# The edge stage of a graph-attention kernel: edge lists held in SBUF, one-hot matrices transposed on TensorE, weights summed as row columns

### What is the reference?

```python
for h in range(Ws.shape[0]):
    Wx = x @ Ws[h] + Wb[h]
    s = Wx[v_tgt] @ a_w[h, :d] + Wx[v_src] @ a_w[h, d:] + a_b[h]
    s = jax.nn.leaky_relu(s, negative_slope=0.2)
    alpha = _segment_softmax(s, v_tgt, n)
    outs.append(jax.ops.segment_sum(alpha[:, None] * Wx[v_src], v_tgt, num_segments=n))
return jnp.stack(outs, axis=1).reshape(n, -1)
```

### Which lines change?

The edge lists of all groups are loaded into SBUF in the first stage, and the broadcast targets and the node numbers are loaded no more. VectorE builds only the edge-by-node one-hots, as F32; TensorE transposes them in batches of four, and ScalarE copies the batches out. Both are done two groups ahead. The exponentials are written over the scores in columns 512 to 519 of the gathered rows, so that one row holds the weighted features and the weights; TensorE sums it in two halves of 260 columns. GpSimd waits once for a group's buffer in place of once for each tile. The last 32 edges become a fourteenth tile of the twelfth group. The loops over groups are written out.

The core of the diff (removed lines only where they say what goes):

```diff
...
+        onehot_T = sb("onehot_T", [P, TM * P], F32R)
...
+        psN = [[bank[2 * b + h][:, 0:HALF] for h in range(2)] for b in range(2)]
+        psS = [bank[4], bank[5]]
+        psT = [bank[6], bank[7]]
...
+        AHEAD = 2
+        WEAVE = 6
+        TURNS = (6, 8, 9, 10)
+        SCORES = 12
...
-                    sp.dma_start(target[b][0:ne, 0:nt],
-                                 dst[bass.ds(at, ne * nt)].rearrange("(p t) -> p t", t=nt)).then_inc(loaded[b], 16)
-                    sp.dma_start(targets_row[b][:, 0:ne * nt],
-                                 dst[bass.ds(at, ne * nt)].partition_broadcast(P)).then_inc(loaded[b], 16)
-                    sp.dma_start(source[b][0:ne, 0:nt],
-                                 src[bass.ds(at, ne * nt)].rearrange("(p t) -> p t", t=nt)).then_inc(loaded[b], 16)
-                    sp.dma_start(window[b][:, :], window_table[bass.ds(base, P), :]).then_inc(loaded[b], 16)
-                    sp.dma_start(nodes[b][:, :],
-                                 node_numbers[0, bass.ds(base, P)].partition_broadcast(P)).then_inc(loaded[b], 16)
...
+                def body(p):
+                    for g in range(NG):
+                        base = sp.value_load(bases[0:1, bass.ds(group(p, g), 1)], min_val=0, max_val=NP - 1)
+                        sp.wait_ge(windows_split, group(p, g) + 1)
+                        sp.dma_start(window[g % SETS][:, :], window_table[bass.ds(base, P), :]).then_inc(window_loaded[g % SETS], 16)
+
+                every_pass(sp, body)
...
+                def gather(p, g):
+                    pool.wait_ge(summed, group(p, g) + 1)
+                    pool.sem_inc(carrier, 1)
+                    for t in range(tiles(g)):
+                        col = g * TG + t
                         nc.gpsimd.indirect_dma_start(
+                            G[g % SETS][:, t, :], None, source_table,
+                            bass.IndirectOffsetOnAxis(ap=edge_source[:, col:col + 1], axis=0)).then_inc(gathered[g % SETS], 16)
+
+                def add(p, g):
+                    base = pool.value_load(bases[0:1, bass.ds(group(p, g), 1)], min_val=0, max_val=NP - 1)
+                    pool.wait_ge(flushed, group(p, g) + 3)
+                    pool.wait_ge(added, 16 * (group(p, g) + 2))
+                    nc.gpsimd.dma_start(sums[bass.ds(base, P), :], flush[g % 2][:, :],
                                         accum_op=ALU.add).then_inc(added, 16)
...
+                def body(p):
+                    for g in range(NG):
+                        gather(p, g)
+                        if g >= AHEAD:
+                            add(p, g - AHEAD)
+                    for g in range(NG - AHEAD, NG):
+                        add(p, g)
+
+                nc.gpsimd.iota(positions[:, :], [[1, P]], 0, 0, allow_small_or_imprecise_dtypes=True).then_inc(positions_ready, 1)
+                rounds = every_pass(pool, body)
+                pool.wait_ge(added, 16 * (rounds * NG + 2))
...
-                    nc.vector.tensor_scalar(
-                        onehot_T[b][:, 0:nt * ne].rearrange("n (t p) -> n t p", t=nt),
-                        targets_row[b][:, 0:nt * ne].rearrange("n (p t) -> n t p", t=nt),
-                        window[b][:, 2 * H:2 * H + 1], None, ALU.is_equal).then_inc(onehots_ready, 1)
...
+                def weigh(g, t0, t1):
                     for t in range(t0, t1):
+                        rows = G[g % SETS][:, t, 0:D].rearrange("p (h d) -> p h d", h=H)
                         nc.vector.tensor_tensor(
                             rows, rows,
+                            G[g % SETS][:, t, D:ROW].rearrange("p (h o) -> p h o", o=1).broadcast_to([P, H, DH]),
+                            ALU.mult).then_inc(weighted, 1)
+
+                def body(p):
+                    for g in range(AHEAD):
+                        early(p, g)
+                    for g in range(NG):
+                        logits(p, g)
+                        dve.wait_ge(weights_ready, group(p, g) + 1)
+                        weigh(g, 0, WEAVE)
+                        if g + AHEAD < NG:
+                            early(p, g + AHEAD)
+                        weigh(g, WEAVE, tiles(g))
+
+                every_pass(dve, body)
...
+                def read_out(p, g):
+                    act.wait_ge(summed, group(p, g) + 1 + SETS)
+                    act.wait_ge(added, 16 * (group(p, g) + 1))
+                    nc.scalar.activation(flush[g % 2][:, 0:HALF], psN[g % 2][0], ACT.Copy)
+                    nc.scalar.activation(flush[g % 2][:, HALF:ROW], psN[g % 2][1], ACT.Copy).then_inc(flushed, 1)
+
+                def copy_turned(p, g):
+                    act.wait_ge(scored, group(p, g) + 1)
+                    for i in range(NB):
+                        t0, t1 = i * BATCH, min((i + 1) * BATCH, tiles(g))
+                        act.wait_ge(turned, NB * group(p, g) + i + 1)
+                        nc.scalar.activation(onehot_T[:, t0 * P:t1 * P], psT[i % 2][:, 0:(t1 - t0) * P], ACT.Copy).then_inc(copied, 1)
+
+                def body(p):
+                    for g in range(AHEAD):
+                        copy_turned(p, g)
+                    for g in range(NG):
+                        exponentials(p, g)
+                        if g > 0:
+                            read_out(p, g - 1)
+                        if g + AHEAD < NG:
+                            copy_turned(p, g + AHEAD)
+                    read_out(p, NG - 1)
+
+                every_pass(act, body)
...
-                        nc.tensor.matmul(psN[b][:, :], onehot[b][0:ne, t, :].bitcast(F32), G[b][0:ne, t, 0:D],
-                                         start=(t == 0), stop=(t == nt - 1))
-                        nc.tensor.matmul(psD[b], onehot[b][0:ne, t, :],
-                                         weight_parts[b][0:ne, t, :, :].rearrange("p i h -> p (i h)"),
-                                         start=(t == 0), stop=(t == nt - 1)).then_inc(summed[b], 1)
...
+                def turn(p, g, i):
+                    if i == 0:
+                        pe.wait_ge(onehots_ready, group(p, g) + 1)
+                    pe.wait_ge(copied, NB * group(p, g) + i + 1)
+                    for t in range(i * BATCH, min((i + 1) * BATCH, tiles(g))):
+                        at = (t - i * BATCH) * P
+                        last = nc.tensor.transpose(psT[i % 2][:, at:at + P], onehot[g % SETS][:, t, :], ident[:, :])
+                    last.then_inc(turned, 1)
+
+                def score(p, g):
+                    pe.wait_ge(copied, NB * group(p, g) + NB + 2)
+                    pe.wait_ge(logits_ready, group(p, g) + 1)
+                    for t in range(tiles(g)):
+                        last = nc.tensor.matmul(psS[g % 2][:, t * 4 * H:(t + 1) * 4 * H], onehot_T[:, t * P:(t + 1) * P],
+                                                window_parts[g % SETS][:, :, :].rearrange("p i s -> p (i s)"), start=True, stop=True)
                     last.then_inc(scored, 1)
 
+                def body(p):
+                    for g in range(AHEAD):
+                        for i in range(NB):
+                            turn(p, g, i)
+                        score(p, g)
+                    for g in range(NG):
+                        pe.wait_ge(flushed, group(p, g) + 1)
+                        for t in range(tiles(g)):
+                            pe.wait_ge(weighted, p * TILES + g * TG + t + 1)
+                            for h in range(2):
+                                last = nc.tensor.matmul(psN[g % 2][h], onehot[g % SETS][:, t, :],
+                                                        G[g % SETS][:, t, h * HALF:(h + 1) * HALF],
+                                                        start=(t == 0), stop=(t == tiles(g) - 1))
+                            if g + AHEAD < NG:
+                                if t in TURNS:
+                                    turn(p, g + AHEAD, TURNS.index(t))
+                                if t == SCORES:
+                                    score(p, g + AHEAD)
+                        last.then_inc(summed, 1)
+
+                every_pass(pe, body)
...
-                    step(nc.vector.tensor_tensor(S[:, t0:t1, D:ROW], S[:, t0:t1, D:ROW], S[:, t0:t1, ROW:SROW], ALU.add))
```

More of the change, by code:

```diff
@@ L28 @@
 TAIL = E - NG * GE
+TILES = NG * TG + 1
 ROW = D + H
-SROW = D + 2 * H
+HALF = ROW // 2
 WR = 24
@@ L65, in build @@
         window_table = nc.dram_tensor("window_table", [WROWS, WR], F32, kind="Internal").ap()
[L66 to L67 removed]
+        sums = nc.dram_tensor("sums", [WROWS, ROW], F32, kind="Internal").ap()
         sums_row = nc.dram_tensor("sums_row", [2, KC * NP], F32, kind="Internal").ap()
@@ L116, in build, with project_nodes @@
                     W1, b1, W2, b2, out)
-def project_nodes(nc, sem, bank, X, ident, bases, passes, wide_range, scores, window, source_table,
-                  window_table, node_numbers, sums, added, x, dst, Ws, Wb, a_w, a_b):
```

(169 more changed lines are left out.)

131 lines of the change are left out of this document (50 added, 81 removed).

### What does the profiler show before the change?

One profiled execution on the slowest core, in us unless ns is written; L12 is line 12 of the kernel. 1 busy time (PEld: TensorE's weight loads), 2 busy tenths in 40 slices (PEclk: granted clock), 3 DMA queues, 4 the chain that ended last, 5 costly groups with the idle time before them and its releaser, 6 DMA issues. The chain is left out here.

```text
span 1145.2 us, 12779 instructions
## 1 busy us (share of the span) xinstructions
PE 939.5 (82%) x4000; PEld 655.1 (57%) x4000; DVE 533.0 (47%) x912; ACT 290.1 (25%) x544; POOL 333.9 (29%) x282
## 2 busy tenths in 40 slices
PE   0791578878786179975999999999959999999998
PEld 0680234434443167762555565566549858888887
DVE  7452586786864346754344334423334142222222
ACT  1010000000001334321445344434323402222222
POOL 6003777777730151002000000000001203333332
PEclk9995797878878589985999999989968979999999
DMA  5315788888852400000000000000020200111002
GB/s 157 133 56 177 233 256 227 240 251 242 235 140 29 169 0 1 0 5 33 1 1 0 0 0 0 0 1 1 0 79 1 75 1 9 57 45 37 0 0 90
DMA packets 52181, 85.30 MB, mean 74 GB/s; under 512 B 23045, under 2 KB 28805, under 8 KB 52146
## 3 DMA queue, kind: packets, MB, share of 16 engines
q0 software_dynamic: 15120, 48.10, 15.0%
q1 hardware_dynamic: 33170, 32.75, 9.0%
q10 hardware_dynamic: 3856, 4.02, 1.0%
HBM read 72.91 MB, written 11.93 MB: 74 GB/s over the span
## 5 line engine op out<-in xcount | busy, mean ns | idle before, releaser
L838 PE MATMUL psum<-G,onehot 128*128 128x512 f32 x314 | 184.7, 731 | 52.6 <-DVE G L777 52.6
L710 POOL DMA_INDIRECT G<-source_table,source x157 | 167.9, 1070 | 63.5 <-issue 57.7
L1803 DVE SCALAR_TENSOR_TENSOR X<-psum,gates,X 128x512 f32<-128x512 f32 x80 | 60.1, 751 | 148.0 <-PE psum L1835 148.0
L1364 DVE TENSOR_REDUCE neg_max<-psum 128x1 f32<-128x128 f32 (+4 forms) x80 | 68.1, 851 | 113.1 <-PE psum L1425 95.6
L838 PEld LDWEIGHTS psum<-G,onehot 128*128 128x128 f32 x314 | 55.0, 219 | 97.5 <-DVE G L777 72.4
L1467 PE MATMUL psum<-PT,Vs 128*128 128x256 f32 (+3 forms) x352 | 107.1, 450 | 0.0
L840 PE MATMUL psum<-weight_parts,onehot 128*128 128x16 f32 (+1 forms) x157 | 102.6, 654 | 0.0
L1323 ACT ACTIVATE PT<-psum 128x256 f32<-128x256 f32 (+3 forms) x176 | 71.0, 434 | 108.8 <-PE psum L1457 108.4
L777 DVE TENSOR_TENSOR G<-G,weight 128x512 f32<-128x512 f32 (+1 forms) x157 | 97.5, 687 | 0.0
L1731 POOL TENSOR_TENSOR hid_lo<-hid,hid_hi 128x1024 fp32r<-128x1024 f32 (+1 forms) x24 | 48.4, 2030 | 146.0 <-ACT hid_hi L1764 146.0
L1467 PEld LDWEIGHTS psum<-PT,Vs 128*128 128x128 f32 x352 | 65.8, 198 | 28.8 <-issue 17.1
(11 more groups left out here) (242 smaller groups left out, 1696.0 us busy)
## 6 DMA issues: line engine op xcount, KB each, us to landing
targets_row<-in_dst_dram SPq DMA_DIRECT2D x12, 832.0 KB, 5.2
expert_raw<-in_L_ffn_W_dram SPq DMA_DIRECT2D x16, 512.0 KB, 4.7
sums<-flush POOLq DMA_DIRECT2D x13, 264.0 KB, 4.9
sums<-zeros POOLq DMA_DIRECT2D x1, 2640.0 KB, 9.5
source_table<-row SPq DMA_DIRECT2D x10, 260.0 KB, 2.0
G<-source_table,source POOLq DMA_INDIRECT x157, 4.0
sums_then_results<-sums ACTq DMA_DIRECT2D x1, 2112.0 KB, 14.7
out_dram<-X SPq DMA_DIRECT2D x4, 512.0 KB
```

What stands on the lines that cost most here:

```text
L710: nc.gpsimd.indirect_dma_start(G[b][0:ne, t, :], None, source_table, bass.IndirectOffsetOnAxis(ap=source[b][0:ne, t:t + 1], axis=0)).then_ ...
L838: nc.tensor.matmul(psN[b][:, :], onehot[b][0:ne, t, :].bitcast(F32), G[b][0:ne, t, 0:D], start=(t == 0), stop=(t == nt - 1))
L1364: nc.vector.tensor_reduce(to, region[s % 2][:, 0:k1 - k0], X_AXIS, ALU.max, negate=True).then_inc(maxed, 1)
L1803: nc.vector.scalar_tensor_tensor(X[:, t, :], psE[t % NO][:, :], gates[:, t, bass.ds(e, 1)], X[:, t, :], ALU.mult, ALU.add).then_inc(mixed, 1)
```

### How fast was the old version?

| quantity | value |
|---|---|
| median of 3 runs | 1147.99 us |
| span of the profiled execution | 1145.2 us |
| busy in that span: TensorE, VectorE, GpSimd, ScalarE | 939.5, 533.0, 333.9, 290.1 us |
| first gather starts; first load of the next stage is issued | 102.43 us; 378.42 us |
| 160 to 385 us: busy TensorE, VectorE, GpSimd, ScalarE | 171.60, 149.69, 135.83, 17.46 us of 225 |
| 160 to 385 us: granted TensorE clock, DMA share | 0.82, 0.70 |
| gathers (L710), mean of one | 1070 ns, 157 of them |
| one-hot transposed by VectorE (L755), mean of one in the edge stage | 2821 ns, 12 of them |

### Did it help?

New time over old: 0.9743, so faster.

The changed kernel takes 1115.72 us (median of 6, 1114.83 to 1123.95) against 1147.24 (median of 6, 1145.62 to 1149.65); the ratio is 0.9743, with a 95% interval of 0.9712 to 0.9774. The profiled execution is the longest of the six, 1123.95 us, with a span of 1122.2 us.

A forecast was written before the change was run, and what follows sets the result against it. GpSimd's gathers were to become the edge stage's bound at 18.4 us a group for the chain's 20.43; 24 us from 12 groups and some 4 more, about 28, come off, giving 1120 us, between 1107 and 1137.

The forecast's parts named there:

- A chain, not an engine, set the pace: Edge stage before: VectorE and TensorE wait for each other's one-hots and scores, so a group takes 20.43 us.
- The gathers become the bound, at 18.4 us a group: Edge stage after: GpSimd's gathers set the pace, at 17.6 to 19.15 us a group, say 18.4.
- a floor of 17.6 us: GpSimd's least time per group: 13 gathers at 0.95 + 0.30 us plus 1.33 for the add.
- one interval of 19.15: GpSimd before: adds of successive groups start 19.15 us apart, at 305.61 and 324.76, with 13 gathers between.
- The sum: Whole saving: 24 us from 12 groups plus some 4 more, about 28 us, giving 1120 us.
- the start and the removed 32-edge turn: Edge stage: a first gather without edge loads ahead and no 32-edge turn save some 4 us.
- The first term: Edge stage: 12 groups times 20.43 less 18.4 us saves 24 us.
- the second: Edge stage: the earlier first gather and the removed 32-edge turn save some 4 us.
- TensorE's cost: TensorE after: sums 12.6 us, scores 1.6, transposes some 2 to 3, together 16 to 17 a group.
- The feared 1.5 us: TensorE's sums: if a tile takes 1.5 us for 0.97, a group takes 23.5, ending at 1180 us; slower: 0.08.
- The lists and broadcasts: Edge loads: without them ahead, the first gather, with the removed 32-edge turn, saves some 4 us.

### Why was the prediction right?

The main cause of the gain: before, a chain between VectorE and TensorE set a group's turn, 20.13 us in the mean, and the change makes that chain shorter than GpSimd's gathers, so that the edge stage now runs at their pace, 18.41 us. Two runs show it from both sides. With one-hots and scores made one group ahead in place of two, and all else of the change kept, the turn went back to 19.28 us, VectorE waited for the scores again, and the time rose to 1134.14 us. With nine of the 157 gathers left out, VectorE and TensorE doing all their work, the edge stage ended 10.45 us earlier.

**A chain, not an engine, set the pace.** Right. Leaving out VectorE's 3.06 us transposed compare alone in the kernel before took the turn to 18.55 us (1131.92 us), and moving one-hots and scores two groups ahead alone to 19.19 us (1137.66 us); in both, the wait for the scores became a wait for gathers. The change does both, and neither alone gives all of its 31 us.

The prediction left out one part of this chain, TensorE's clock. The timeline of TensorE before:

```profile
253.50 2.07 PE L838 MATMUL psum<-G,onehot 128*128 128x512 f32 x2 [3.46 <-DVE G L777]
...
255.44 2.06 PE L838 MATMUL psum<-G,onehot 128*128 128x512 f32 x2
...
257.36 2.01 PE L838 MATMUL psum<-G,onehot 128*128 128x512 f32 x2
...
259.23 1.10 PE L838 MATMUL psum<-G,onehot 128*128 128x512 f32 x2
```

TensorE stands for 3.46 us until VectorE, behind its two compares, has multiplied the next rows. Then three tiles take 1.91 us each for 0.97: the granted clock from 253.50 to 259.20 us is 0.50, the lower of its two levels (1.2 GHz). These tiles stand ahead of the scores that VectorE waits for, so some 2.8 us of the turn are the slower clock, and the same wait and the same slow tiles recur in each turn from 171 to 300 us. The 20.5 us of this turn less 2.8 are 17.7 us, below the gathers' 18.4; by this estimate the chain would not have held the stage at full clock, but no run separates the clock from the rest of the chain. With the transposed compare left out, TensorE stood 0.71 us at this place (239.53 us) and ran on at a granted clock of 1.00. With one-hots and scores one group ahead in the changed kernel, a group's first seven tiles took 8.09 us in a turn of 19.0 us and 9.43 us in a turn of 20.3, with a granted clock of 0.67 and 0.50 at their start.

**The gathers become the bound, at 18.4 us a group.** Right; 18.41 measured. That it came out so near is in part luck: 18.4 was taken from the middle between a floor of 17.6 us and one interval of 19.15, and what decides between them, how long VectorE's instructions hold the gathers, was not named. In the kernel before with one-hots and scores two groups ahead, the gathers were the bound as well, at 19.19 us.

**The sum.** Forecast: 24 us from twelve turns and 4 from the start and the removed 32-edge turn, 28 together. The profiles show 26.5 in this stage (378.42 to 351.89), differently split: eleven turns of 1.72 us are 18.9; the first group's logits start 3.4 us earlier (123.15 to 119.76), and the way from the twelfth group's first logits to the next stage is 4.2 us shorter (33.85 to 29.65). The first term was oversized, since a turn of the steady state, 20.43 us, was taken for all and for twelve turns, and the second undersized; the two errors nearly cancel. The medians differ by 31.5 us, the two profiled executions by 23.0. The 5 us above the stage are not explained: the stages after it took 766.8 us in the profiled execution before, 770.3 after, and 761.2 in the run with only the broadcast put back, without a change between the kernels there beyond a smaller load and one addition less.

**TensorE's cost.** The feared 1.5 us for a tile's sums in four half-width instructions did not come; a tile takes 0.88 us, against 0.97 before with the weights summed apart. Four transposes take 0.44 us (223.72 to 224.16) and a group's scores 1.71.

**The lists and broadcasts.** Putting the 832 KB broadcast of each group back, unread, gave 1118.07 us and the same pace of gathers; the smaller lists were not put back. Of this part only the earlier first gather shows: 98.8 to 100.4 us in the runs of the changed kernel, 101.9 to 102.4 in those that load the lists in the edge stage.

**The gathers' run.** It fell from 223.7 to 218.3 us, which the prediction left open. The moment at which gathers meet VectorE's one-hot compare is not the reason: over 0.95 us each, the gathers issued inside it lost 9.6 us before and 10.2 after. Those issued inside multiplications of the gathered rows lost 9.1 us before and 1.8 after. Why they meet the multiplications better stays open.

### What carries over to other kernels?

When two engines each wait for the other within a turn, add up the chain as well as each engine's work, and compare it with the next bound: here the most to be had was 20.1 less 18.4 us a turn, whichever link was taken out. Look also at the clock behind a wait inside such a chain: here it made the turn some 2.8 us longer. Once a producer sets the pace, the work that remains to be saved is the producer's: thirteen gathers a group at 1.25 us and more. Slack on another engine is not free when its instructions hold the producer.

### What did the runs show of the hardware?

A gather issued while VectorE runs the one-hot compare (two F32 operands from SBUF) is held until the compare ends, and one issued inside a multiplication of the gathered rows (two F32 operands from SBUF as well) until that multiplication ends. The changed kernel's timeline of the two engines:

```profile
178.80 1.89 DVE L714 TENSOR_TENSOR onehot<-positions,target_rel 128x1664 f32<-128x1664 f32 x1
179.44 2.08 POOL L675 DMA_INDIRECT G<-source_table,edge_source  x1 [0.30 <-issue]
...
215.96 1.89 DVE L714 TENSOR_TENSOR onehot<-positions,target_rel 128x1664 f32<-128x1664 f32 x1
...
217.11 1.56 POOL L675 DMA_INDIRECT G<-source_table,edge_source  x1 [0.30 <-issue]
```

The gather ends at 181.52 and 218.67 us, 0.83 and 0.82 us behind the compare's end at 180.69 and 217.85, wherever in the compare it began; in all 12 groups of the changed kernel the distance is 0.81 to 0.83 us. So the cost, mostly 0.6 or 1.1 us, depends on where in the compare the gather starts; the gather that began 0.10 us ahead of the second of these compares, at 215.86 us, took 0.95.

The multiplications do the same. In the changed kernel the gather at 139.27 us, inside the multiplication from 138.92 to 139.61, took 1.16 us and ended 0.82 us behind it. All 66 gathers that began inside one there took, within 0.08 us, the time to the end of that multiplication and 0.82 us more, or 0.95 us where that is longer. Most took 0.95, since gathers 1.25 us apart meet multiplications 0.63 us apart at the same point again and again. One gather, in the kernel before with one-hots and scores two groups ahead, was held through seven multiplications:

```profile
320.90 4.29 DVE L771 TENSOR_TENSOR G<-G,weight 128x512 f32<-128x512 f32 x7
...
321.29 4.71 POOL L704 DMA_INDIRECT G<-source_table,source  x1 [0.30 <-issue]
```

Not every VectorE instruction holds a gather: with the 3.06 us compare of integers against one value per partition put back, the gather issued at 246.62 us, inside the one from 245.40, took 0.95 us.

The Trainium skill, in "SBUF — State Buffer", section "SBUF: two separate sides", says that VectorE and GpSimd share a pair of ports as an exclusive lock, which an instruction holds for its whole length, and that a VectorE instruction with two SBUF inputs takes it only against a GpSimd instruction that reads SBUF. The trace agrees, in that the hold lasts to the end of instructions with two operands in SBUF, 0.81 to 0.83 us behind which the gather ends. The gather's row numbers lie in SBUF; that it is their reading which is held, no run here shows.

TensorE's granted clock between 160 and 300 us was 0.90 of full speed after and 0.83 before, a mean of its two levels, 1.2 and 2.4 GHz. Before, it was 0.50 from 253.50 to 259.20 us, behind 3.46 us in which TensorE stood, and 1.00 from 259.30 to 262.60. After, TensorE stood for 2.14 us ahead of a group's first sums, from 228.42 to 230.57 us, and the clock was 0.50 from there to 235.00; there the slower tiles fall behind the logits that wait for gathers, and the turn is no longer for them to set.
